# Attention turns in another order, attention and retention written out for all turns

**Profile.** One profiled execution on the slowest core, in us unless ns is written; L12 is line 12 of the kernel. 1 busy time (PEld: TensorE's weight loads), 2 busy tenths in 40 slices (PEclk: granted clock), 3 DMA queues, 4 the chain that ended last, 5 costly groups with the idle time before them and its releaser, 6 DMA issues. The chain is left out here.

```text
span 1093.6 us, 31502 instructions
## 1 busy us (share of the span) xinstructions
PE 978.4 (89%) x9858; PEld 715.5 (65%) x9858; DVE 710.5 (65%) x1509; ACT 642.1 (59%) x1320; POOL 707.5 (65%) x1531
## 2 busy tenths in 40 slices
PE   6999999699989999359999999999999999973776
PEld 5888888489956766235766666666666666642554
DVE  5777777685534444235777888777887778735752
ACT  4666766412223443115788888888888788762552
POOL 4666676467735555456688888888888888635003
PEclk9999999799989999756999999999999999996988
DMA  8500000131123332363344444344444344302000
GB/s 321 246 0 0 0 0 0 40 106 54 50 72 82 84 81 66 92 192 92 112 118 138 120 133 125 117 120 135 115 131 120 112 134 122 112 16 65 12 3 20
DMA packets 84095, 99.99 MB, mean 91 GB/s; under 512 B 10590, under 2 KB 68158, under 8 KB 83646
## 3 DMA queue, kind: packets, MB, share of 16 engines
q1 hardware_dynamic: 78782, 87.97, 27.0%
q0 software_dynamic: 5248, 11.15, 3.2%
HBM read 61.78 MB, written 36.47 MB: 90 GB/s over the span
## 5 line engine op out<-in xcount | busy, mean ns | idle before, releaser
L1319 DVE TENSOR_REDUCE a_neg_max<-a_slot 128x4 f32<-128x1024 f32 x256 | 301.6, 1220 | 89.8 <-PE a_slot L1460 88.2
L1406 ACT ACTIVATE a_pT<-a_slot 128x1024 f32<-128x1024 f32 x256 | 255.6, 1026 | 16.1 <-PE a_slot L1476 14.5
L1476 PE MATMUL a_slot<-a_q_stack,a_k_stack 75*128 75x256 bf16 x1024 | 156.7, 276 | 3.9 <-issue 1.7
L1460 PE MATMUL a_slot<-a_k_stack,a_q_stack 72*128 72x256 bf16 x1024 | 149.8, 281 | 9.0 <-DMA a_k_stack<-part_dram 6.9
L1491 PE MATMUL a_ps_o<-a_pT,a_v_pad 128*32 128x256 f32 x2048 | 138.1, 387 | 0.0
L1460 PEld LDWEIGHTS a_slot<-a_k_stack,a_q_stack 72*128 72x128 bf16 x1024 | 93.5, 100 | 50.9 <-issue 22.0
L702 POOL DMA_INDIRECT y_rows<-m_total,m_token x80 | 76.6, 957 | 67.2 <-ACT m_total L855 53.3
L1476 PEld LDWEIGHTS a_slot<-a_q_stack,a_k_stack 75*128 75x128 bf16 x1024 | 91.7, 98 | 34.4 <-DVE a_neg_max L1319 10.1
L325 DVE TENSOR_TENSOR r_score<-ps_score,r_decay 128x512 f32<-128x512 f32 x128 | 81.5, 678 | 10.1 <-PE ps_score L477 10.0
L1491 PEld LDWEIGHTS a_ps_o<-a_pT,a_v_pad 128*32 128x32 f32 x2048 | 53.6, 109 | 48.4 <-issue 26.3
L695 POOL DMA_INDIRECT sorted_in<-h,m_slot x64 | 63.9, 998 | 26.1 <-issue 18.6
(11 more groups left out here) (292 smaller groups left out, 2132.4 us busy)
## 6 DMA issues: line engine op xcount, KB each, us to landing
a_q_stack<-part_dram SPq DMA_DIRECT2D x64, 288.0 KB
a_k_stack<-part_dram SPq DMA_DIRECT2D x64, 288.0 KB
part_dram<-a_part SPq DMA_DIRECT2D x64, 192.0 KB, 2.7
sorted_in<-h SPq DMA_DIRECT2D x10, 528.0 KB, 14.0
m_xe<-sorted_in SPq DMA_DIRECT2D x40, 132.0 KB, 2.3
expert_up<-in_eu_dram SPq DMA_DIRECT2D x1, 4096.0 KB, 25.7
part_dram<-a_part SPq DMA_DIRECT2D x64, 64.0 KB, 3.5
out_dram<-e_x_plus_h SPq DMA_DIRECT2D x32, 128.0 KB, 1.8
```

The costliest lines, as they stand in the source:

```text
L1319: nc.vector.tensor_reduce(neg_max[:, p, half, t, g * UNIT:(g + 1) * UNIT], slots[SLOT_OF["m", j]][:], AX.X, ALU.max, negate=True).then_inc ...
L1406: nc.scalar.activation(pT[:, j % PT_RING], slots[SLOT_OF["e", j]][:], ACT.Exp).then_inc(e_read, 1)
L1460: ins = nc.tensor.matmul(slots[SLOT_OF["m", j]][:, q], q_stack[0:QK_ROWS, p, half, head, t * P:(t + 1) * P], k_stack[0:QK_ROWS, p, half, h ...
L1476: ins = nc.tensor.matmul(slots[SLOT_OF["e", j]][:, q], k_stack[0:EXP_ROWS, p, half, head, t * P:(t + 1) * P], q_stack[0:EXP_ROWS, p, half, ...
```

**Timings so far.**

| what | value |
|---|---|
| median of 3 runs | 1094.35 us (1092.17 to 1096.04) |
| the profiled execution: time, span | 1095.34 us, 1093.6 us |
| TensorE matmul busy in the span | 978.4 us (89%) |
| VectorE, ScalarE, GpSimd busy in the span | 710.5, 642.1, 707.5 us |
| busy in 100 us of the attention loop (700 to 800 us): TensorE, VectorE, ScalarE, GpSimd | 98.77, 79.02, 81.24, 85.15 us |
| maxima, VectorE, 256 of them | 301.6 us busy, 1220 ns each |
| exponentials, ScalarE, 256 of them | 255.6 us busy, 1026 ns each |
| mean granted TensorE clock | 0.944 |

**Reference program.**

```python
# retention, 8 heads, chunks of 64
attn = jnp.einsum('bhid,bhjd->bhij', qc, kc) * D
o_intra = jnp.einsum('bhij,bhje->bhie', attn, vc)
o_inter = jnp.einsum('bhid,bhde->bhie', qc * decay_q[None, :, :, None], S)
...
# attention, 16 heads of 8 channels
q = (hidden_states @ Wq.T + bq).reshape(b, s, HEADS, HEAD_DIM)
k = (hidden_states @ Wk.T + bk).reshape(b, s, HEADS, HEAD_DIM)
v = (hidden_states @ Wv.T + bv).reshape(b, s, HEADS, HEAD_DIM)
q = q * SCALE
scores = jnp.einsum('bqhd,bkhd->bhqk', q, k)
probs = jax.nn.softmax(scores.astype(jnp.float32), axis=-1).astype(scores.dtype)
out = jnp.einsum('bhqk,bkhd->bqhd', probs, v).reshape(b, s, d)
return out @ Wo.T + bo
```

**Modification.** Two parts. `pipeline` is called with `first = B`, so that no round is looped any more, in retention (its lists are unchanged) and in attention, on every engine; all 32 turns are written out. In attention the lists of all engines get another order and in part other lags, and the score units another order and other slots. VectorE's wait before the statistics also names two semaphores of the steps before.

```diff
--- before.py
+++ after.py
@@ -64,11 +64,12 @@
 
     for it in range(first):
         written(it)
-    with engine.Fori(first // turns, n // turns) as k:
-        for turn in range(turns):
-            for step, lag in steps:
-                c = turn - lag
-                step(k * turns + c, c % turns, k + c // turns)
+    if first < n:
+        with engine.Fori(first // turns, n // turns) as k:
+            for turn in range(turns):
+                for step, lag in steps:
+                    c = turn - lag
+                    step(k * turns + c, c % turns, k + c // turns)
     for it in range(n, n + 1 + max(lag for _, lag in steps)):
         written(it)
 
@@ -280,7 +281,7 @@
                 after(pool, oT_sum, s - 1)
                 nc.gpsimd.tensor_tensor(q_late[:, p], q_sum[:], q_decay[:], ALU.mult).then_inc(q_late_done, 1)
 
-            pipeline(pool, [(keep_h2, 6), (inv_std2, 5), (decay_q, 3), (inv_std1, 0), (keep_h2T, 5)], B, FIRST)
+            pipeline(pool, [(keep_h2, 6), (inv_std2, 5), (decay_q, 3), (inv_std1, 0), (keep_h2T, 5)], B, B)
 
         @block.vector
         def _(dve):
@@ -371,7 +372,7 @@
 
             D_ = [(decay_scores(tile), 3) for tile in range(RT)]
             pipeline(dve, [(stats1_of, 0), (settle2, 5), (decayed_k, 3), (moments2, 5), D_[0], D_[1], (settle1, 0), D_[2],
-                           (mask_state, 3), (moments1, 0), D_[3], (residual, 4), (stats2_of, 4), (choose_early, 6)], B, FIRST)
+                           (mask_state, 3), (moments1, 0), D_[3], (residual, 4), (stats2_of, 4), (choose_early, 6)], B, B)
 
         @block.scalar
         def _(act):
@@ -432,7 +433,7 @@
                                ps_tail[:, 0:TPS * NE].rearrange("p (t e) -> p t e", t=TPS)).then_inc(logits_kept, 1)
 
             pipeline(act, [(copy_qk, 3), (copy_v, 3), (copy_hT, 2), (copy_h2T, 6), (norm1, 1), (copy_logits, 6), (copy_oT, 4),
-                           (norm2, 5)], B, FIRST)
+                           (norm2, 5)], B, B)
             nc.scalar.preload_act_table(ACT.Sigmoid)
 
         @block.tensor
@@ -521,7 +522,7 @@
                 ins.then_inc(logits_sum, 1)
 
             pipeline(pe, [(scores, 3), (sum_values, 4), (route, 6), (sum_state, 3), (project_qk, 2), (output, 4),
-                          (transpose_h, 1), (project_kv, 2), (transpose_h2, 5)], B, FIRST)
+                          (transpose_h, 1), (project_kv, 2), (transpose_h2, 5)], B, B)
 
 
 def constants():
@@ -988,9 +989,9 @@
 
 
 
-UNITS = (("e", 4, 5, 0), ("e", 5, 5, 2), ("m", 6, 4, 1), ("m", 7, 4, 0), ("e", 6, 5, 2), ("e", 7, 5, 1),
-         ("m", 0, 3, 2), ("m", 1, 3, 1), ("e", 0, 4, 0), ("e", 1, 4, 2), ("m", 2, 3, 0), ("m", 3, 3, 1),
-         ("e", 2, 4, 2), ("e", 3, 4, 0), ("m", 4, 3, 1), ("m", 5, 3, 2))
+UNITS = (("e", 6, 5, 2), ("m", 7, 4, 0), ("e", 7, 5, 1), ("m", 0, 3, 2), ("e", 0, 4, 1), ("m", 1, 3, 0),
+         ("e", 1, 4, 2), ("m", 2, 3, 1), ("e", 2, 4, 0), ("m", 3, 3, 2), ("e", 3, 4, 1), ("m", 4, 3, 0),
+         ("m", 5, 3, 2), ("e", 4, 4, 1), ("m", 6, 3, 0), ("e", 5, 4, 1))
 SLOT_OF = {(kind, j): slot for kind, j, _, slot in UNITS}
 
 
@@ -1172,8 +1173,8 @@
                 after(sp, out_done, s + 1)
                 sp.dma_start(by_token(out, s), x_plus_h[:, p]).then_inc(out_stored[p], 16)
 
-            pipeline(sp, [(give_max(1), 4), (store_out, 9), (fill(0), 2), (give_max(0), 3), (fill(1), 2),
-                          (store_parts, 1)], B, ROUNDS)
+            pipeline(sp, [(fill(1), 4), (store_parts, 3), (store_out, 9), (give_max(1), 5),
+                          (fill(0), 3), (give_max(0), 4)], B, B)
             for p in range(2):
                 sp.wait_ge(out_stored[p], 16 * B // 2)
             for p in range(2):
@@ -1276,8 +1277,8 @@
                 nc.gpsimd.tensor_tensor(x_plus_h[:, p], x_sb[:, bass.ds(s * TPS, TPS), :], h3, ALU.add
                                         ).then_inc(out_done, 1)
 
-            pipeline(pool, [(inv_std3, 8), (bias, 5), (inv_std, 1), (weigh, 9), (split_max(0), 4), (add_given, 0),
-                            (pad_v, 4), (split_qk(0), 2), (split_qk(1), 2), (split_max(1), 4)], B, ROUNDS)
+            pipeline(pool, [(split_max(0), 5), (weigh, 9), (add_given, 0), (split_qk(0), 3), (inv_std, 2),
+                            (split_max(1), 5), (split_qk(1), 3), (bias, 5), (pad_v, 4), (inv_std3, 8)], B, B)
 
         @block.vector
         def _(dve):
@@ -1296,6 +1297,8 @@
                 ins.then_inc(preset_v, 1)
 
             def given_added(s, p, r):
+                after(dve, stats_done, s - 1)
+                after(dve, ve_done, 2 * (s - 2))
                 after(dve, added, s + 1)
 
             def stats_of(s, p, r):
@@ -1357,10 +1360,10 @@
                 after(dve, product_done, s + 1)
                 nc.vector.tensor_reduce(w_tok[:, bass.ds(s * TPS, TPS)], product[:, p], AX.X, ALU.add).then_inc(w_done, 1)
 
-            pipeline(dve, [(given_added, 0), (maximum(7), 4), (add_up, 9), (stats_of, 0), (moments3, 7),
-                           (maximum(0), 3), (maximum(1), 3), (settle, 0), (add_y, 6), (moments, 0),
-                           (maximum(2), 3), (maximum(3), 3), (normalise, 5), (y_is_added, 6), (maximum(4), 3),
-                           (maximum(5), 3), (stats3_of, 6), (maximum(6), 3), (settle3, 6), (preset_v_pad, 0)], B, ROUNDS)
+            pipeline(dve, [(given_added, 0), (maximum(0), 4), (add_up, 9), (add_y, 7), (maximum(1), 4),
+                           (maximum(2), 4), (moments3, 8), (stats_of, 0), (y_is_added, 7), (maximum(3), 4),
+                           (normalise, 6), (maximum(4), 4), (moments, 1), (stats3_of, 7), (maximum(5), 4),
+                           (settle3, 7), (maximum(6), 4), (settle, 0), (maximum(7), 4), (preset_v_pad, 0)], B, B)
 
         @block.scalar
         def _(act):
@@ -1425,10 +1428,11 @@
                                                bias=shift3[:, p, t:t + 1], scale=rstd3[:, p, t:t + 1])
                 ins.then_inc(h3_done, 1)
 
-            pipeline(act, [(norm3, 7), (exponential(3), 4), (copy_qk, 1), (exponential(4), 4), (copy_maxT(0), 3),
-                           (exponential(5), 4), (copy_v, 1), (copy_o(0), 4), (exponential(6), 4),
-                           (exponential(7), 4), (copy_oT, 5), (norm, 0), (exponential(0), 3), (exponential(1), 3),
-                           (copy_o(1), 4), (copy_maxT(1), 3), (copy_hT, 0), (exponential(2), 3)], B, ROUNDS)
+            pipeline(act, [(copy_qk, 1), (exponential(4), 4), (copy_maxT(0), 3), (copy_o(0), 4),
+                           (exponential(5), 4), (exponential(6), 4), (copy_v, 1), (exponential(7), 4),
+                           (copy_oT, 5), (exponential(0), 3), (norm, 0), (copy_maxT(1), 3), (exponential(1), 3),
+                           (copy_o(1), 4), (copy_hT, 0), (exponential(2), 3), (exponential(3), 3),
+                           (norm3, 6)], B, B)
 
         @block.tensor
         def _(pe):
@@ -1495,9 +1499,9 @@
                 return step
 
 
-            TURNS = (("max0", 4, maxT_copied, 2, 0), ("v", 2, v_copied, 1, 0), ("oT", 6, oT_copied, 1, 0),
-                     ("y", 6, y_added, 1, 0), ("max1", 4, maxT_copied, 2, 1), ("hT", 1, hT_copied, 1, 0),
-                     ("token", 5, otok_copied, 1, 0), ("qk", 1, qk_copied, 1, 0))
+            TURNS = (("v", 2, v_copied, 1, 0), ("oT", 6, oT_copied, 1, 0), ("y", 6, y_added, 1, 0),
+                     ("max1", 4, maxT_copied, 2, 1), ("hT", 1, hT_copied, 1, 0), ("token", 5, otok_copied, 1, 0),
+                     ("qk", 1, qk_copied, 1, 0), ("max0", 3, maxT_copied, 2, 0))
 
             def misc_free(name, s):
 
@@ -1569,14 +1573,14 @@
                                            start=True, stop=True)
                 ins.then_inc(y_done, 1)
 
-            pipeline(pe, [(for_exponential(4), 5), (values(1), 5), (transpose_max(0), 4), (for_exponential(5), 5),
-                          (for_maximum(6), 4), (for_maximum(7), 4), (project_v, 2), (for_exponential(6), 5),
-                          (for_exponential(7), 5), (values(2), 5), (for_maximum(0), 3), (transpose_o, 6),
-                          (for_maximum(1), 3), (for_exponential(0), 4), (output, 6), (for_exponential(1), 4),
-                          (values(3), 5), (for_maximum(2), 3), (transpose_max(1), 4), (for_maximum(3), 3),
-                          (for_exponential(2), 4), (transpose_h, 1), (values(0), 4), (by_token, 5),
-                          (for_exponential(3), 4), (for_maximum(4), 3), (for_maximum(5), 3),
-                          (project_qk, 1)], B, ROUNDS)
+            pipeline(pe, [(for_exponential(6), 5), (project_v, 2), (for_maximum(7), 4), (for_exponential(7), 5),
+                          (values(2), 5), (for_maximum(0), 3), (transpose_o, 6), (for_exponential(0), 4),
+                          (for_maximum(1), 3), (output, 6), (for_exponential(1), 4), (for_maximum(2), 3),
+                          (transpose_max(1), 4), (values(3), 5), (transpose_h, 1), (for_exponential(2), 4),
```

(4 more changed lines are left out.)

**Effect.** New time over old: 0.9881, so faster.

The kernel with the change takes 1080.73 us (median of 5 runs, 1078.87 to 1082.37), against 1094.35 us before (1092.17 to 1096.04, 5 runs on the same chip). The ratio is 0.9881, 95% interval 0.986 to 0.9902: 13.6 us less, 13 by the ratio. It lies in the range that was forecast.

What follows compares the result with a forecast made beforehand. The prediction took TensorE's static order to bound attention's loop. It expected 8 us less from the new order's shorter TensorE waits plus 2 us from the loops, giving 1085 us, range 1068 to 1099 us.

Steps and rivals of the forecast that it cites:

- The loops: In retention and attention together, writing out the looped turns was to save 0 to 4 us.
- the reading of counts: Step counts per 20 or 40 us window in retention and attention were taken to show written and looped turns alike.
- TensorE bounds the attention stage and the others only delay it: In attention's loop TensorE, busy 98.8 of 100 us, sets the pace; other engines matter only where it waits for their reads.
- The added waits cost nothing that shows: The written form's extra semaphore waits, already present in the first written turns, were to have no visible cost.
- The order: In attention, the new order was to cut TensorE's waits by 0.24 us a turn, 8 us in all.
- Ramp and tail keep their length: The start and end of the pipeline were to take as long as before, since the last steps keep their lags.
- a fourth of TensorE's waits for other engines: In attention, this share of TensorE's 20.1 us of waits in 320 us was to go, 0.24 us a turn.
- The way to the other side: In attention, maxima with fewer steps before their transpose might make TensorE wait 0.4 us more a turn, ending at 1107 us.

**Why the prediction was right, and where it was not.**

**The total was right.** 1085 us with 1068 to 1099 was forecast, 1080.7 measured: 10 us less against 13.6. The mechanism was half right. The loops were priced too low and the waits at nothing, and these two errors cancel in part, so that the total came out this near is partly luck.

**The loops were undersized: 0 to 4 us forecast, 6 to 7 found.** With every list of retention and attention written out and the old order kept, the kernel took 1086.5 us against 1093.4, 6.9 us less by the medians (ratio 0.9948, 0.9924 to 0.9973). Retention lost its long turns of 6.17 us, one in two, for 5.79 us: 12 passes of 0.39 us, and its last residual starts at 198.6 us instead of 203.4. The step that failed was the reading of counts: 14 multiplies of scores by the decay in 20 us, taken for the written form and the looped one alike. The grain is one in 14 or 7%, where the effect is 0.39 us in 12, or 3%. And the window taken for the written form, 40 to 60 us, lies in the loop already, whose first round starts its score matmuls at 39.9 us; the written stretch from 20 to 40 us has 15. In attention, 44 score matmuls in 20 us and 84 in 40 could not show 0.6 us in 30. The start of one step a turn, read for four turns in a row, shows both to 0.01 us.

**"TensorE bounds the attention stage and the others only delay it" was wrong for the kernel before.** A busy share of 98.8% says little, since matmul ends are modelled. In the loop of the kernel before it was GpSimd's list, at 85% busy, that held every second turn back. Written out for TensorE in retention and GpSimd in attention alone, the kernel took 1083.65 us (ratio 0.993, 0.9906 to 0.9955) and every turn of 15.38 us became 14.76. Written out for GpSimd in retention and TensorE in attention alone, it took 1093.98 us (ratio 1.0018). GpSimd's gap at the start of a pass is 0.58 us where the same place in the other turn has 0.22. That is only part of what its loop costs GpSimd: a looped pass takes 30.15 us, in which it hardly waits for another engine (2.2 us in 320), while written out it needs 14.75 us less 0.45 of waiting, or 28.6 for two turns. By this estimate the loop costs GpSimd some 1.3 us a pass; the kernel saw 0.6, because at 14.75 us a turn GpSimd waits for others again. For the kernel after, GpSimd at least is ruled out: with one GpSimd step cut from 0.73 to 0.22 us its turns stayed at 14.64 us and the time at 1079.6, while shorter waits on TensorE shortened them.

**"The added waits cost nothing that shows" was wrong.** In the written form, where sequence numbers are constants, TensorE's waits for a free score slot or for the shared PSUM bank name every earlier user, 96 a turn instead of 24. With only the nearest user named in rounds 10 to 31 and nothing else changed, turns fell from 14.64 to 14.42 us and the kernel took 1075.8 us (ratio 0.984, 0.9814 to 0.9865), against 1080.7 (0.9881, 0.986 to 0.9902): about 5 us that the change gives back, 0.22 us a turn. With TensorE's list looped again, which brings the same short waits, it took 1074.35 us with the same turns. In the old order TensorE's written list makes turns of 14.87 us where its looped list makes 14.75. The forecast set attention's first turns, which are written out in the kernel before as well, against the looped ones by their counts; the first four take 14.87 us each, the looped ones 15.07 in the mean, too near for the count, and each form hid its own cost in that comparison.

**The order: 8 us forecast, about 7 found, by another way.** The full change against all lists written out in the old order: ratios 0.9881 and 0.9948, 7.4 us by the spans of the profiled executions. That is its worth with the long waits on TensorE in both kernels. With only TensorE's list in retention and GpSimd's in attention written out, which has the short waits, the same order brought 11.4 us (1083.65 us in the old order, 1072.22 in the new). By the starts of VectorE's reciprocal, once a turn in attention, 26 turns take 381.5 us instead of 387.0 (5.5 us, 0.21 a turn), the last five 65.5 instead of 67.6, and the stretch from the first maximum to the first reciprocal 34.4 instead of 36.9; 2.1 us go again in what follows the last reciprocal, where VectorE's last step waits 3.23 us for GpSimd's product instead of 0.94, and the profile has 1.6 us more between retention's last residual and the first maximum and 0.9 less behind attention. "Ramp and tail keep their length" was wrong: the ramp lost 2.5 us, the last five turns 2.0, and the end gained 2.1. The forecast had a fourth of TensorE's waits for other engines go, 20.1 us in 320; their sum went to 13.0 us, but that went with GpSimd's loop and not with the order: with GpSimd's list written out in the old order the waits for its split and for the copy of q and k are gone, and 10.8 us are left. Nor were these waits a price. They are idle time of the weight load, which runs beside the matmuls; the matmuls stood idle 2.93 us in 300, while the turns lost 0.43 us each, some 8.6 us in 20 turns. That 8 us came out near is luck. Which part of the new order makes the turn 0.21 us shorter, the alternation of units, the slots or the lags, was not isolated.

**The way to the other side was real, in one form.** The forecast feared that the maxima, split, copied and transferred in fewer steps, would come late to TensorE. With the new order and the loops kept, TensorE's matmuls wait 8.9 us in 320 for that transfer (its weight loads, beside them, 9.5), some 0.4 us a turn as feared, and the kernel takes 1091.1 us (ratio 0.9985, 0.9966 to 1.0003), hardly less than before. In the full change the wait is not in the list.

**The main cause of the measured 13.6 us, then**: about half is that the loops are gone (6.9 us with all lists written out in the old order), and about half the new order (7.4 us by the spans), which brings 1.6 us by the ratio where all loops stay. The loops cost 0.39 us in each of 12 passes in retention, in TensorE's list, and 0.6 us in 9 of 11 passes in attention, in GpSimd's. The gain would be larger but for TensorE's longer list of waits, which takes some 5 us back. How the order shortens a turn stays open.

Part of the 16.5 us by which the spans of the profiled executions differ goes with the clock: from attention's first row maximum on, the kernel before stays at the granted clock of 1.2 GHz for 27 us, the one after for 21. The kernel with only GpSimd's list in retention and TensorE's in attention written out, whose retention ends as late as before, has 39.3 us from the first maximum to the first reciprocal with a clock that rises 28 us after the maximum; the two old-order kernels whose retention ends at 198.6 and 198.7 us have 36.9 and 37.2 with 22 and 23 us of it. So some 2.3 us of that stretch go with the moment at which the clock rose; whether the clock is their cause, and why it rose earlier, was not tried.

The Trainium skill, "Advanced Engine Details and Errata", section Control Flow Timing, gives some 108 ns for a compare-and-branch. No row here shows the branch by itself, so this is neither borne out nor refuted; the whole end of a pass costs more, 0.39 us on TensorE in retention and 0.36 us in GpSimd's first gap in attention, with whatever else the loop does there.

The Trainium skill, "Runtime: NRT & Kernel Launch", section Instruction fetch mechanics, says that straight-line code is fetched ahead while it runs, and prefers full unrolling. The trace agrees with the first: the instruction queue moved 0.67 MB before and 1.36 MB after (41 and 83 packets), and retention's turns are even at 5.79 us. With the second it agrees only in part, since the fastest kernel of this study, 1072.2 us, has the new order, keeps the loops in all lists but TensorE's in retention and GpSimd's in attention, and moved 0.90 MB.

**What to carry to other kernels.**

Read a software pipeline by the start of one step a turn, over some turns in a row: an uneven pair of turns was here the mark of the loop, and counts in windows are too coarse for it. Write the lists out one at a time, that of the engine that sets the pace first, and keep the loop where its removal brings nothing, as with TensorE's list in attention. Look in a written list at what the constants do to the waits: where the nearest user's wait implies the earlier ones, as in the steady rounds here, name it alone, or the written form gives back part of what it brought.

**What the hardware showed that was not expected.**

- The end of a loop pass costs 0.39 us in TensorE's list in retention, where TensorE is busy 58.4 and 58.5 of 60 us (60 to 120 and 120 to 180), and the looped form of GpSimd's list in attention costs the kernel 0.6 us a pass. In GpSimd's list in retention and TensorE's in attention it costs the kernel nothing (1093.98 us with these two written out, 1093.4 before). In the full change with TensorE's waits short, its loop in attention costs nothing either: 14.42 us a turn with and without it, at 299.66 of 300 us busy in both.
- 72 more waits a turn on TensorE, all on semaphores that the nearest user's wait implies, cost 0.22 us a turn, 3 ns each in the mean. They show as issue time ahead of the first product after a string of them: 5.1 us in 320 ahead of the q and k projection, 0.2 without them.
- TensorE at 99.8% busy (299.41 of 300 us from 600 to 900) still had 0.3 us a turn to give: at 300.00 of 300 us the turns are 14.33 us instead of 14.64.
